# Last MLP columns of two halves in one chunk, another order of the last attention chunks, two MLP tiles ahead of an output projection

## The edit

Three parts. First, of the last MLP chunk (columns 2688 to 2729 of each half) both halves are put into one block of 128 columns, `a` in the lower 64 and `g` in the upper 64, so that the tile of that chunk is 8 matmuls into one bank; ScalarE reads partitions 64 to 127 of it, VectorE 0 to 63, and the upper half of the product's buffer is zeroed once a layer by GpSimd. Second, the last chunks of stage 0 run as (6,0) (6,1) (6,2) (7,0) (7,1) (7,2) (6,3) (7,3), with the projections of pair 7 over 42 steps at up to 3 matmuls instead of 25 steps at up to 4; the "W" jobs left when layer 0 begins are mixed with the window jobs; the "X" jobs are made ready at other steps; the bf16 copy and the residual sum of GpSimd move ahead of other work of their step, and the table fold of layer 0 moves into chunk (7,0). Third, the first two of the nine early MLP tiles are planned ahead of the last four "o" tiles.

```diff
+HIDL = NHC - 1
@@ prep_weights
+        w1c = [np.concatenate([a_w[:, c * 128:(c + 1) * 128], g_w[:, c * 128:(c + 1) * 128]], axis=1) for c in range(NHC)]
+        c = HIDL * 128
+        w1c[HIDL] = np.concatenate([a_w[:, c:c + 64], g_w[:, c:c + 64], np.zeros((D, 128), np.float32)], axis=1)
...
@@ Plan.step
-                self.push(kind, l, t, 0, now + (2 if t >= 12 and kind == "h" else 6 if kind == "X" and t < 11 else 3))
+                self.push(kind, l, t, 0, now + (2 if t >= 12 and kind == "h" else 6 if kind == "X" and t < 7 else 5 if kind == "X" else 3))
@@ Plan.attention
-        self.pairs([(6, 0), (6, 1)], 25, 4)
-        for p, j in ((7, 0), (7, 1), (6, 2), (7, 2), (6, 3), (7, 3)):
+        self.pairs([(6, 0), (6, 1), (6, 2)], 42, 3)
+        for p, j in ((7, 0), (7, 1), (7, 2), (6, 3), (7, 3)):
@@ Plan.layer
+        rows = [j for j in self.queue if j[1][0] == "W"]
+        self.queue = [j for j in self.queue if j[1][0] != "W"]
         self.window_jobs(l, 0)
+        for i, j in enumerate(rows):
+            self.queue.insert(min(i + i // 2 + 1, len(self.queue)), j)
...
+        first = [(cc, b) for cc in range(3) for b in range(3)]
+        for cc, b in first[:2]:
+            self.step(mlp=(l, cc, b))
         for t in range(12, 16):
             for h in range(2):
                 self.push("o", l, t, h)
         while self.queue or self.open:
             self.step(8)
-        first = [(cc, b) for cc in range(3) for b in range(3)]
-        for cc, b in first:
+        for cc, b in first[2:]:
             self.step(mlp=(l, cc, b))
@@ gpsimd_program
+                    if kind == "g" and a == NP - 1 and b == 0 and i == 12:
+                        gpsimd_fold(e, 0, 0)
...
+                for t in added.pop(now, []):
+                    ...
+                for what, stage, t in st.ex:
+                    if what == "L2" and stage == 0:
+                        ...
+                        e.tensor_copy(m.XB[t % 2], m.XR[t % 4]).then_inc(s.P_xb, xb.up())
+                        if t + 4 < NT:
+                            added.setdefault(now + (6 if t < 7 else 3), []).append(t + 4)
                 for g in st.done:
...
-                for what, stage, t in st.ex:
-                    ...
-                            added.setdefault(now + 3, []).append(t + 4)
-                for t in added.pop(now, []):
-                    ...
@@ tensor_hidden
             if i < 3:
                 e.wait_ge(s.S_exp, layer_u1[l])
-                e.wait_ge(s.V_oe, lchunk[(l, NW - 1, LP - 1)] + 1)
+                if p == 2:
+                    e.wait_ge(s.V_oe, lchunk[(l, NW - 1, LP - 1)] + 1)
...
+            if cc == HIDL:
+                e.wait_ge(s.V_h2, NM * l + prev + 1)
+                for c in range(NF):
+                    k = e.matmul(bank(2 * p), m.W1[cc % 4][:, c * 256:c * 256 + 128], m.XW[b][:, c, :], start=c == 0, stop=c == 7)
+                k.then_inc(s.T_g, 1)
+                return
@@ vector_program
+                    if cc == HIDL:
+                        e.wait_ge(s.P_hz, NW * (l + 1))
+                        e.scalar_tensor_tensor(m.H2[b][cc][0:64, :], bank(2 * mlp_pair(i)[0])[0:64, :], b1c[0:64, cc:cc + 1],
+                                               m.GL[i % 3][0:64, :], ALU.add, ALU.mult).then_inc(s.V_h2, 1)
+                        continue
@@ scalar_program
+                    if cc == HIDL:
+                        e.activation(m.GL[i % 3][0:64, :], bank(2 * mlp_pair(i)[0])[64:128, :], AF.Gelu,
+                                     bias=b1c[64:128, NHC + cc:NHC + cc + 1]).then_inc(s.S_gel, 1)
+                        continue
```

More of the change, by code:

```diff
@@ L134, in prep_weights @@
         g_b = np.zeros(HIDP, np.float32); g_b[:HID] = b1[HID:]
-        w[f"l{l}_w1"] = np.stack([rows(np.concatenate([a_w[:, c * 128:(c + 1) * 128], g_w[:, c * 128:(c + 1) * 128]], axis=1), NF)
-                                  for c in range(NHC)])
-        w[f"l{l}_b1"] = np.ascontiguousarray(np.concatenate([a_b.reshape(NHC, 128).T, g_b.reshape(NHC, 128).T], axis=1))
+        w1c = [np.concatenate([a_w[:, c * 128:(c + 1) * 128], g_w[:, c * 128:(c + 1) * 128]], axis=1) for c in range(NHC)]
+        c = HIDL * 128
+        w1c[HIDL] = np.concatenate([a_w[:, c:c + 64], g_w[:, c:c + 64], np.zeros((D, 128), np.float32)], axis=1)
+        w[f"l{l}_w1"] = np.stack([rows(v, NF) for v in w1c])
+        b1c = np.concatenate([a_b.reshape(NHC, 128).T, g_b.reshape(NHC, 128).T], axis=1)
+        b1c[64:128, NHC + HIDL] = b1c[0:64, NHC + HIDL]
+        w[f"l{l}_b1"] = np.ascontiguousarray(b1c)
         w2p = np.zeros((HIDP, D), np.float32)
@@ L510, in build_nc @@
     NM = len(mlp_order[0])
+    NA = NM - 4
     def mlp_pair(i):
@@ L624, in build_nc @@
               "V_x0", "V_lb", "V_h2", "V_w2",
-              "P_one", "P_kq", "P_sq", "P_ot", "P_xr", "P_xb", "P_tab", "P_ab", "P_own", "P_lone")
+              "P_hz", "P_one", "P_kq", "P_sq", "P_ot", "P_xr", "P_xb", "P_tab", "P_ab", "P_own", "P_lone")
         D_x = [s.D_x0, s.D_x1, s.D_x2, s.D_x3]
@@ L838, in gpsimd_program @@
                         gpsimd_fold(e, l, a + 1)
+                for t in added.pop(now, []):
+                    e.wait_ge(D_xr[t % 4], 16 * (t // 4 + 1))
+                    e.tensor_tensor(m.XR[t % 4], m.XR[t % 4], m.BO, ALU.add).then_inc(s.P_xr, xr.up())
+                for what, stage, t in st.ex:
+                    if what == "L2" and stage == 0:
+                        e.wait_ge(s.V_ln, ln_index(0, t) + 1)
+                        if t >= 2:
+                            job_done(e, "X", 0, t - 2, 0)
+                        e.tensor_copy(m.XB[t % 2], m.XR[t % 4]).then_inc(s.P_xb, xb.up())
+                        if t + 4 < NT:
+                            added.setdefault(now + (6 if t < 7 else 3), []).append(t + 4)
                 for g in st.done:
@@ L895, in gpsimd_program @@
                         e.wait_ge(s.P_ot, n + 1)
-                for what, stage, t in st.ex:
[L897 to L902, removed]
-                            added.setdefault(now + 3, []).append(t + 4)
-                for t in added.pop(now, []):
-                    e.wait_ge(D_xr[t % 4], 16 * (t // 4 + 1))
-                    e.tensor_tensor(m.XR[t % 4], m.XR[t % 4], m.BO, ALU.add).then_inc(s.P_xr, xr.up())
                 if st.mlp is not None:
@@ L921, in gpsimd_program @@
                         e.dma_start(out=m.W2[:, k * D:(k + 1) * D], in_=dins[f"l{l}_w2"][:, k * D:(k + 1) * D]).then_inc(s.D_w2, 16)
+                        if k == 0:
+                            for bb in range(NW):
+                                e.memset(m.H2[bb][HIDL], 0.0).then_inc(s.P_hz, 1)
                 if st.w2 is not None:
@@ L959, in gpsimd_layer @@
                 after_w2(e, 0)
-            gpsimd_fold(e, l, 0)
+            if l == 1:
+                gpsimd_fold(e, 1, 0)
             for w in range(1 if l == 0 else 3):
@@ L1289, in vector_program @@
                     e.wait_ge(s.S_gel, j + 1)
[L1290 to L1294, removed]
+                    if cc == HIDL:
[3 more added lines that the diff above has]
+                        continue
+                    e.wait_ge(s.T_a, NA * l + i + 1)
+                    e.scalar_tensor_tensor(m.H2[b][cc], bank(2 * mlp_pair(i)[0]), b1c[:, cc:cc + 1], m.GL[i % 3],
                                            ALU.add, ALU.mult).then_inc(s.V_h2, 1)
@@ L1538, in scalar_program @@
                         e.wait_ge(s.V_h2, j - 2)
-                    e.activation(m.GL[j % 3], bank(2 * mlp_pair(i)[0] + 1), AF.Gelu,
+                    if cc == HIDL:
+                        e.activation(m.GL[i % 3][0:64, :], bank(2 * mlp_pair(i)[0])[64:128, :], AF.Gelu,
+                                     bias=b1c[64:128, NHC + cc:NHC + cc + 1]).then_inc(s.S_gel, 1)
+                        continue
+                    e.activation(m.GL[i % 3], bank(2 * mlp_pair(i)[0] + 1), AF.Gelu,
                                  bias=b1c[:, NHC + cc:NHC + cc + 1]).then_inc(s.S_gel, 1)
```

## What the kernel has to compute

```python
# stage 0: 16 heads of 64 over 2048 tokens
q, k = _rope(q, k)
attn = softmax(einsum('bhqd,bhkd->bhqk', q, k) * scale)
y = einsum('bhqk,bhkd->bhqd', attn, v)
x = _layernorm(x + (y @ wo_w + wo_b))
# HID = int(1024 * 4 * 2 / 3) = 2730, DEPTH = 2
def _layer(x, wqkv, qs, ksc, wo, lg, lb, w1, b1, w2, b2):
    ...                               # windowed attention -> o
    x = x + o @ wo
    h = shift_token(x)
    h = (h - mu) / jnp.sqrt(var + 1e-05) * lg + lb
    h = h @ w1 + b1                   # 1024 -> 2 * 2730
    a, g = jnp.split(h, 2, axis=-1)
    h = a * gelu(g)
    return x + h @ w2 + b2
```

## Baseline

| | before |
|---|---|
| median of the runs (lowest to highest) | 2401.31 us (2397.94 to 2415.35) |
| profiled execution, its own time | 2400.16 us |
| its span on the slowest core (others from 2385.3) | 2398.6 us |
| PE busy / DVE / ACT / POOL | 2111.0 (88%) / 1165.9 / 1111.7 / 667.9 us |
| the chain that ended last | PE 69%, DVE 13%, issue 9%, ACT 4%, DMA 3%, POOL 2% |
| PE lines of that chain | L1190 25%, L1205 13%, L1074 7%, L1016 5% |

### Profiler output for the unedited kernel

How to read it: one execution, slowest core, us unless ns; L and a number is a source line. 1 busy time by engine, 2 the same in 40 slices (tenths; PEclk the granted TensorE clock), 3 DMA queues, 4 the chain that set the end, 5 groups by cost and what they waited for, 6 DMA issues and landing times.

```text
span 2398.6 us, 33731 instructions; the slowest of 8 cores (2385.3 to 2398.6 us)
## 1 busy us (share of the span) xinstructions
PE 2111.0 (88%) x10384; PEld 858.7 (36%) x10384; DVE 1165.9 (49%) x1791; ACT 1111.7 (46%) x1308; POOL 667.9 (28%) x550
## 2 busy tenths in 40 slices
PE   5899899889889778776899999997777689999998
PEld 2322222222223233333344444443333344444443
DVE  4565665556646567776522221115677642222355
ACT  1288778888766426666211211224666531211100
POOL 3232333334424366221020002216432001000353
PEclk9899999999989889998999999999999899999999
DMA  8100002300012231224273212423022437221243
GB/s 212 40 1 10 10 1 45 62 10 1 27 44 106 79 118 41 97 86 125 99 131 61 36 27 78 142 97 115 14 84 91 136 110 127 38 45 18 101 172 123
DMA packets 51642, 177.70 MB, mean 74 GB/s; under 512 B 6672, under 2 KB 7056, under 8 KB 49040
## 3 DMA queue, kind: packets, MB, share of 16 engines
q1 hardware_dynamic: 36352, 124.15, 14.5%
q0 software_dynamic: 15120, 51.39, 12.4%
HBM read 184.95 MB, written 41.95 MB: 95 GB/s over the span
## 4 chain that ended last, share of the span: by engine, by line
PE 69%; DVE 13%; issue 9%; ACT 4%; DMA 3%; POOL 2%; DVEq 1%; ACTq 0%; POOLq 0%; SPq 0%
PE PS L1190 25%; PE PS L1205 13%; PE PS L1074 7%; PE PS L1016 5%; PE PS L1119 4%; PE PS L1158 3%; PE PS L1109 2%; PE PS L1154 2%; PE PS L1130 2%; DMA ARENA<-x 2%; PE PS L1086 2%; DVE ARENA L1259 1%; PE PS L1164 1%; ACT ARENA L1470 1%; DVE ARENA L1375 1%
## 5 line engine op out<-in xcount | busy, mean ns | idle before, releaser
L1470 ACT ACTIVATE ARENA<-PS,gbias 128x1024 bf16<-128x1024 f32 x512 | 552.0, 1115 | 135.8 <-PE PS L1017 131.2
L1190 PE MATMUL PS<-ARENA 128*128 128x512 bf16 x2816 | 613.6, 381 | 0.0
L1190 PEld LDWEIGHTS PS<-ARENA 128*128 128x128 bf16 x2816 | 276.3, 98 | 333.5 <-issue 5.3
L1294 DVE SCALAR_TENSOR_TENSOR ARENA<-PS,b_s,ARENA 128x512 bf16<-128x512 f32 x176 | 132.1, 751 | 456.7 <-ACT ARENA L1539 455.4
L1539 ACT ACTIVATE ARENA<-PS,b_s 128x512 f32<-128x512 f32 x176 | 120.8, 687 | 464.1 <-PE PS L1190 464.0
L1074 PE MATMUL PS<-ARENA 128*128 128x512 bf16 x1024 | 313.4, 394 | 10.8 <-ACT ARENA L1470 9.9
L1205 PE MATMUL PS<-ARENA 128*128 128x512 bf16 x1408 | 306.5, 379 | 4.2 <-DVE ARENA L1294 4.2
L1016 PE MATMUL PS<-ARENA 64*128 64x512 bf16 x512 | 202.3, 396 | 31.3 <-ACT ARENA L1470 28.9
L1017 PE MATMUL PS<-ARENA 64*128 64x512 bf16 x512 | 203.5, 398 | 0.0
L1205 PEld LDWEIGHTS PS<-ARENA 128*128 128x128 bf16 x1408 | 137.0, 98 | 167.6 <-issue 5.2
L915 POOL DMA_DIRECT2D ARENA<-l_w x36 | 19.0, 528 | 603.2 <-PE PS L1190 603.2
(11 more groups left out here) (120 smaller groups left out, 2575.8 us busy)
## 6 DMA issues: line engine op xcount, KB each, us to landing
ARENA<-spill_x SPq DMA_DIRECT2D x80, 512.0 KB, 4.1
spill_x<-ARENA SPq DMA_DIRECT2D x64, 512.0 KB, 2.7
ARENA<-l_w POOLq DMA_DIRECT2D x44, 512.0 KB, 5.1
ARENA<-x SPq DMA_DIRECT2D x32, 512.0 KB, 5.3
ARENA<-l_w POOLq DMA_DIRECT2D x44, 256.0 KB, 7.7
ARENA<-xpos SPq DMA_DIRECT2D x8, 1024.0 KB, 7.3
ARENA<-spill_x SPq DMA_DIRECT2D x32, 256.0 KB, 2.8
out<-ARENA SPq DMA_DIRECT2D x16, 512.0 KB, 2.7
```

Of the source, the lines that this page charges most:

```text
L1190: k = e.matmul(bank(2 * p + ag), m.W1[cc % 4][:, c * 256 + ag * 128:c * 256 + ag * 128 + 128], m.XW[b][:, c, :], start=c == 0, stop=c == 7)
L1294: e.scalar_tensor_tensor(m.H2[b][cc], bank(2 * mlp_pair(i)[0]), b1c[:, cc:cc + 1], m.GL[j % 3], ALU.add, ALU.mult).then_inc(s.V_h2, 1)
L1470: e.activation(exps(u), bank(2 * (u % 2), 2), AF.Exp, bias=gbias[a % 2][:, b:b + 1], scale=GSCALE).then_inc(s.S_exp, 1)
```

## Expected

The prediction took TensorE, busy 88% of the span, to bound the kernel. Its terms summed as 13.8 + 12 + 10 = 36 us saved, so 2366 us, with a range of 2350 to 2381 us.

## On the chip

The changed kernel takes 2363.59 us, median of 4 runs (2361.17 to 2365.01).

What follows compares the result with a forecast made beforehand.

Steps and rivals of the forecast that it cites:

- the shared chunk: MLP's first product, both layers: 64 matmuls of 0.216 us fewer, 13.8 us saved; ScalarE and VectorE should keep pace.
- the early tiles: End of each layer: two MLP tiles fill TensorE's wait of about 7 us; 6 us a layer, 12 in all.
- are missing later from a stretch that is full again: After the hole ahead of the last "o" tiles: the two moved tiles, 6.9 us, shorten a later stretch without idle time.
- part of 1 us: Ahead of the "o" evictions: an extra activation-table load and two VectorE products cost roughly 1 us.
- The last pairs: Last attention chunks and end of stage 0: 9 us and about 8 returned, minus 7; net 10 us.
- 9 us at the start of pair 7: Ahead of chunk (7,0): TensorE's waits of 3.40 and 6.84 us shrink, returning some 9 us.
- 8 at the end of stage 0: Around the end of stage 0: copies ahead, earlier fold and mixed "W" jobs give back about 8 us.
- minus 7 for work pushed behind it: Behind stage 0: some 48 "W" matmuls (10 us) no longer hide beside attention and meet a busy GpSimd; minus 7 us.
- done in time: Start of chunk (7,0): pair 7's projections, rotary sums and bound, over 42 steps, should be ready; some 9 us return.
- The strongest case against: Start of layer 0: displaced work makes GpSimd the limit, costing 50 us instead of 7, against 43 gained; near 2408 us.

## Looking back

### Why the prediction was right in its sum, and wrong in two of its terms

The change makes the kernel about 37 us faster (ratio 0.9848, 2401.31 to 2363.59 us) for three separate causes. The largest is the second part, the new order of the last attention chunks with its helpers: with it alone undone, the kernel took 16.6 us longer, counted between two fixed points of the traces. With the shared MLP chunk alone undone it took 13.6 longer, and with the two early tiles alone undone 7.7, of which 5.7 stands where the tiles are. They add up (38 us against 36.9 between the same two points in the traces), so they hardly share idle time. The forecast was 13.8 for the shared chunk, 12 for the early tiles and 10 for the order: 36 us, 2366 us. One term was 5 to 6 us too large and another 5 to 7 us too small; that they cancel, so that the sum is right to 2.4 us, is luck.

**The shared chunk, forecast 13.8 us: right.** It was priced as 64 matmuls of 0.216 us out of a stretch where matmuls run without a gap. The last four products of each layer take 6.9 us instead of 13.8, and with the chunk in two blocks again the kernel was 13.6 us longer. ScalarE and VectorE kept pace, with 0.97 us left over per tile on VectorE.

**Two tiles ahead of the last "o" tiles, forecast 6 us a layer: 3.9 and 2.8.** At the end of each layer TensorE waited about 7 us ahead of the last output projections ("o"), and two MLP tiles were moved into that hole. It was filled as forecast (the wait in it fell from 14.6 us in the run to 0.9). The step that failed is that the tiles "are missing later from a stretch that is full again". Behind them stands a second wait, that of the transposes of the last token tiles for VectorE's norm; it stood in the kernel before too, and it grew, from 6.0 and 4.6 us in the two layers to 7.0 and 8.7 (medians over the eight cores).

The tiles moved the plan. The norm of token tile 13 stood ahead of the next MLP product in VectorE's order before; now it stood behind it, and VectorE waits 4.13 us for that product's GELU, on all cores and in both layers. ScalarE has first to take the root for another token tile's norm, with a table load of 1.28 us on either side of it. More matmuls also ran at the lower clock, 1.4 us of TensorE's busy time a layer: in layer 1 the two early tiles took 9.2 us on six of eight cores instead of 7.07, and of the tiles that follow a wait of the transposes for the norm, 25 took 4.7 to 6.2 us instead of 3.62, where in the kernel before it was one in each layer on each core, 16 in all.

With that norm planned one step earlier in the changed kernel, one number of the plan, the stretch from the last chunk to the tenth product went from 62.9 and 63.4 us to 57.7 in both layers, and 3 such slow tiles were left. That is 9.1 and 8.5 us better than before the change, more than the 6 us forecast. So the hole was worth its price, and the order of another engine's queue, with the clock, took more than half of it away. No run moved the norm without the two tiles, so what the earlier norm is worth by itself is not shown. The changes of table on ScalarE, which I had put in the sum as part of 1 us, rose from 3 to 7 in this stretch. They stayed at 7 when the time came back, so they cost here through the norm's place, behind the GELU that two of them delay. The Trainium skill, page "ScalarE: Activation LUTs", section "What ACT_TABLE_LOAD costs", gives about 1.28 us for the load and about 1.38 us more for a drain; here the load takes 1.28 us, and in the kernel before the GELU starts 0.02 us behind it (1160.53 and 1.28 to 1161.83), so no second part is seen.

**The last pairs, forecast 10 us: 15.4 between the two traces, 17.2 when undone alone.** The second part lets the projections of the last pair of heads (pair 7) be spread over more of the attention over the whole sequence (stage 0). The three pieces of its price were 9 us at the start of pair 7, 8 at the end of stage 0 and minus 7 for work pushed behind it.
- The start of pair 7 returned 2.6 us and not 9: the two waits went from 3.40 and 6.84 us to 2.96 and 4.59. So "done in time" was wrong; the last projections, sums and bound of pair 7 are still awaited when its first chunk should start.
- The end of stage 0 gave what was forecast, but in one place only. The wait of 8.4 us for GpSimd's products ahead of the seventh of the last eight chunks went, and that chunk fell from 35.7 to 25.9 us. The 14.4 us of waits for GpSimd's bf16 copies behind stage 0 went too, yet TensorE idles as long there as before, 19.6 us against 19.3, since waits for ScalarE and VectorE took their place.
- 32 matmuls of the output projection "W" and 16 transposes moved behind stage 0, not 48 matmuls, and the stretch there grew by 8.5 us, where 7 was forecast.
- What the sum had no term for is the granted clock. Between the end of pair 5 and the end of stage 0 it rose from 0.93 to 0.97, and TensorE's busy time fell by an estimated 4 to 5 us more than the moved work explains. The idle time that it lost there is 11 us. Together that is the 15 us. The Trainium skill, page "TensorE: Matmul & The Clock Gate", section "What's actually happening", says that the array's clock is set by how busy the engine has been lately; the trace agrees, with 21.2 us of idle time at 0.97 against 32.3 at 0.93.

What did it within this part: with the new order and the new place of GpSimd's copy and sum kept, but the other companions taken back (the mixed "W" jobs, the early fold, the other steps of sums and transposes), the chunks of stage 0 were within 1.2 us as short as in the changed kernel, but 7 us more were lost behind them and 2.6 in layer 0, with 11.8 us of waiting for GpSimd instead of 2.6. So the order with the place of copy and sum is worth 4.4 us, the other companions 11. Which of the companions matters most stays open.

**The strongest case against,** that GpSimd becomes the limit at the start of layer 0 and costs 50 us, did not show. The waits for GpSimd there fell from 14.4 us to 2.6, and the 8.5 us by which the stretch grew are nearly all moved matmul work (8.2 us of TensorE's busy time). Without the companions GpSimd held TensorE up for 11.8 us there and the stretch grew by 15.6.

### What to carry to other kernels

Filling a hole pays by what stands behind it too: look up where every other engine's queue puts the next norm or statistics once the filler moves the plan, since one norm behind a product that waited 4.13 us for ScalarE cost 5 us of 9 here. Price a removed wait with the clock that it restores, an estimated 4 to 5 us on 11 in stage 0. Matmuls taken out of a stretch without gaps could be priced closely (13.8 us forecast, 13.6 measured), and moved work is to be counted where it lands.

### What the runs showed that I had not expected

What a wait costs in clock could not be read from its length. On the slowest core a tile of 16 matmuls took 5.30 us behind a wait of 3.64 us, and with the norm of token tile 13 planned earlier 3.62 us behind waits of 1.46 and 1.87 us. But in the kernel with the earlier norm a wait of 2.37 us was followed by 5.30 us on one core and by 3.62 on another, and one of 3.06 us by 3.62. And a product over 64 partitions takes VectorE as long as one over 128 (0.74 against 0.75 us), so halving the partitions saved TensorE's time only.
